# A binary convolution in Winograd form: image 0's sign planes, the place of the transform and of the sums

### What does this kernel compute?

```python
xn = batch_norm(group_norm(x))                    # statistics over all 16 images
t = where(xn > 0, 1, -1)                          # signs
c_sum = sum(clip(xn, -1, 1) * t, axis=channels)   # per pixel: sum of min(|xn|, 1)
y = conv3x3(t, conv_w) + conv_b                   # 256 -> 256 channels
beta_map = (box3x3(c_sum) + b) / (box3x3(count) + b)
out = x + y * beta_map
```

### Which lines change?

For image 0, ScalarE takes the signs of all four groups and VectorE writes T and T8 from them in f16; the earlier path, in which VectorE normalised image 0 and took the sums from that, is gone. For all images, the plane with factor 4 is written by VectorE from T and no longer by ScalarE. The transform of a group stands one group later in the sequences of ScalarE and VectorE, and on VectorE ahead of `mid` and `ends`; `finish` stands three groups behind instead of two. `quarter_sums`, `boxed`, `beta_map`, the loads, the stores and the row load of the sums stand at other places. TensorE's first block of products runs channel half by channel half. Waits and buffers are adapted (not all of it is shown; `normalized` and `first_sum` are removed, `sign` keeps two buffers of u).

```diff
-            def image(n, ahead=None, prep=True, first=False):
+            def map_store(n):
                 sp.wait_ge(bm_ready, n + 1)
                 sp.dma_start(map_rows[n].rearrange("(r w) -> r w", w=W), bm[:, :]).then_inc(bm_stored, 16)
                 sp.wait_ge(bm_stored, 16 * n + 16)
-                map_load(n, 0)
-                if not first:
-                    store(n - 1, 2)
+
+            def image(n, ahead=None):
+
+                store(n - 1, 0)
+                crow_load(n)
+                store(n - 1, 1)
                 if ahead is not None:
                     load(n, ahead, 0)
-                map_load(n, 1)
-                if not first:
-                    store(n - 1, 3)
+                map_store(n)
+                map_load(n, 0)
                 if ahead is not None:
                     load(n, ahead, 1)
-                store(n, 0)
+                store(n - 1, 2)
+                map_load(n, 1)
                 if ahead is not None:
                     load(n, ahead, 2)
+                store(n - 1, 3)
+                if ahead is not None:
                     load(n, ahead, 3)
-                store(n, 1)
-                if prep:
-                    crow_load(n + 1)
-
-            for g in (1, 0, 3, 2):
+
+            for g in range(G4):
                 first_load(g)
...
             def planes(m, g):
                 s, h = 4 * m + g, g // 2
-                at_least(act, cq_done, s)
-                at_least(act, aq_done, s)
-                if by_vector(m, g):
-                    act.wait_ge(u1_ready, 1)
-                else:
-                    act.wait_ge(u_ready, 1 if isinstance(m, int) and s == 0 else s)
-                signs = u[:, int(by_vector(m, g)), h:h + HR + 2]
-                nc.scalar.activation(T[:, 30:60], signs, ACT.Relu, scale=2.0).then_inc(t_ready, 1)
-                nc.scalar.activation(T[:, 1:28:2], signs[:, 1:28:2], ACT.Relu, scale=4.0).then_inc(t_ready, 1)
-                act.wait_ge(t_ready, 3 * s + 1)
-                nc.scalar.activation(T8[:, :], T[:, 30:30 + HR], ACT.Copy, scale=4.0, bias=-3.0).then_inc(t_ready, 1)
+                act.wait_ge(cq_done, s)
+                act.wait_ge(aq_done, s)
+                act.wait_ge(u_ready, s + 1)
+                nc.scalar.activation(T[:, 30:60], u[:, g % 2, h:h + HR + 2], ACT.Relu, scale=2.0).then_inc(t_ready, 1)
...
-                if c == 1:
-                    act.wait_ge(abs_done, 4 * (m - 1) + g + 1)
-                    nc.scalar.activation(r[:, c, 0:HPX], r[:, c, 0:HPX], ACT.Relu, scale=-1.0, bias=1.0)\
-                      .then_inc(q_ready, 1)
+
+            def complement(m, h):
+
+                act.wait_ge(abs_done, 4 * m + 2 * h + 2)
+                nc.scalar.activation(r[:, 1, 0:HPX], r[:, 1, 0:HPX], ACT.Relu, scale=-1.0, bias=1.0)\
+                  .then_inc(q_ready, 1)
...
             act.wait_ge(scale_ready, 2)
             coefficients(0, 0)
             sign(0, 0, 0)
-            planes(0, 0)
-            planes(0, 1)
+            sign(0, 0, 1)
             sign(0, 0, 2)
-            planes(0, 2)
+            absolute(0, 0, 0)
+            absolute(0, 0, 1)
+            complement(0, 0)
+            sign(0, 0, 3)
             snapshot(0, 0, 0)
-            sign(0, 0, 3)
-            planes(0, 3)
+            absolute(0, 0, 2)
+            absolute(0, 0, 3)
+            snapshot(0, 1, 0)
             snapshot(0, 0, 1)
+            complement(0, 1)
             coefficients(1, 1)
             sign(1, 1, 0)
             planes(1, 0)
+            sign(1, 1, 1)
+            snapshot(0, 1, 1)
             channel_sums(0)
-            snapshot(0, 1, 0)
-            sign(1, 1, 1)
+            planes(1, 1)
+            snapshot(0, 2, 0)
             absolute(1, 1, 0)
-
-            def period(n, a, g):
-
-                if g == 0:
-                    coefficients(n + 1, 1 - a)
-                    sign(n + 1, 1 - a, 0)
-                planes(n + 1, g)
-                snapshot(n, g, 0)
-                if g < 3:
-                    sign(n + 1, 1 - a, g + 1)
-                for k in ((0,), (1,), (2, 3), ())[g]:
-                    absolute(n + 1, 1 - a, k)
-
-            planes(1, 1)
+            absolute(1, 1, 1)
+            complement(1, 0)
             sign(1, 1, 2)
-            absolute(1, 1, 1)
-            for g in (2, 3):
-                snapshot(0, g - 1, 1)
-                period(0, 0, g)
-            channel_sums(1)
+            snapshot(0, 2, 1)
+            planes(1, 2)
+            snapshot(0, 3, 0)
+            sign(1, 1, 3)
+            absolute(1, 1, 2)
+            absolute(1, 1, 3)
+            complement(1, 1)
             def image(n, a):
                 for g in range(G4):
                     snapshot(n - 1, 3, 1) if g == 0 else snapshot(n, g - 1, 1)
-                    period(n, a, g)
-                channel_sums(n + 1)
+                    planes(n, 3) if g == 0 else planes(n + 1, g - 1)
+                    if g == 0:
+                        channel_sums(n)
+                        coefficients(n + 1, 1 - a)
+                    snapshot(n, g, 0)
+                    sign(n + 1, 1 - a, g)
+                    for k in ((0,), (1,), (2, 3), ())[g]:
+                        absolute(n + 1, 1 - a, k)
+                        if k % 2:
+                            complement(n + 1, k // 2)
...
-            def products(n, a, g, planes, done):
+            def products(n, a, g, planes, done, by_channels=False):
                 h, co = g // 2, g % 2
-                for bank, k in enumerate(planes):
-                    for i, (ci, digits, dx) in enumerate(TERMS):
-                        lo, hi = max(0, 1 - dx), W - max(0, dx - 1)
-                        last = nc.tensor.matmul(
-                            by_row(acc[:, g % 2, bank, 0:N])[:, :, lo:hi],
-                            U[:, ci, digits, k, dx, co * P:(co + 1) * P],
-                            by_row(V[:, a, ci, VPLANE[k], h])[:, :, lo + dx - 1:hi + dx - 1],
-                            start=(planes is FIRST and i == 0),
-                            stop=(planes is THIRD and i == len(TERMS) - 1), skip_group_check=True)
+                for part in range(CT if by_channels else 1):
+                    if by_channels:
+                        pe.wait_ge(v_ready, part + 1)
+                    for bank, k in enumerate(planes):
+                        for i, (ci, digits, dx) in enumerate(TERMS):
+                            if by_channels and ci != part:
+                                continue
+                            lo, hi = max(0, 1 - dx), W - max(0, dx - 1)
+                            last = nc.tensor.matmul(
+                                by_row(acc[:, g % 2, bank, 0:N])[:, :, lo:hi],
+                                U[:, ci, digits, k, dx, co * P:(co + 1) * P],
+                                by_row(V[:, a, ci, VPLANE[k], h])[:, :, lo + dx - 1:hi + dx - 1],
+                                start=(planes is FIRST and i == 0),
+                                stop=(planes is THIRD and i == len(TERMS) - 1), skip_group_check=True)
                 last.then_inc(done, 1)
-            def first(n, a, g):
+            def first(n, a, g, by_channels=False):
                 at_least(pe, y03_done, 4 * n + g - 1)
...
-            def image(n, a, prep=True):
+            def image(n, a):
                 for g in range(G4):
                     if g % 2 == 0:
                         pe.wait_ge(v_ready, 4 * n + 2 + g)
                     first(n, a, g)
+                    if g == 0:
+                        quarter_sums(n, 0)
+                        quarter_sums(n, 1)
+                    if g == 1:
+                        boxed(n)
                     third(n - 1, 1 - a, 3) if g == 0 else third(n, a, g - 1)
-                    if g == 0:
-                        boxed(n)
                     second(n, a, g)
...
-            pe.wait_ge(v_ready, 2)
-            first(0, 0, 0)
+            first(0, 0, 0, by_channels=True)
+            first(0, 0, 1)
             second(0, 0, 0)
+            third(0, 0, 0)
+            second(0, 0, 1)
             quarter_sums(0, 0)
             quarter_sums(0, 1)
-            first(0, 0, 1)
-            third(0, 0, 0)
-            second(0, 0, 1)
             pe.wait_ge(v_ready, 4)
-            for g in (2, 3):
-                first(0, 0, g)
-                third(0, 0, g - 1)
-                if g == 2:
-                    boxed(0)
-                second(0, 0, g)
-                quarter_sums(1, g - 2)
+            first(0, 0, 2)
+            third(0, 0, 1)
+            boxed(0)
+            second(0, 0, 2)
+            first(0, 0, 3)
+            third(0, 0, 2)
+            second(0, 0, 3)
             with pe.Fori(0, (NI - 2) // 2) as i:
                 image(2 * i + 1, 1)
                 image(2 * i + 2, 0)
-            image(NI - 1, 1, prep=False)
+            image(NI - 1, 1)
             third(NI - 1, 1, 3)
...
```

(200 more changed lines are left out.)

### What did one profiled run look like?

How to read it: one execution, slowest core, us unless ns; L and a number is a source line. 1 busy time by engine, 2 the same in 40 slices (tenths; PEclk the granted TensorE clock), 3 DMA queues, 4 the chain that set the end, 5 groups by cost and what they waited for, 6 DMA issues and landing times. The chain is left out here.

```text
span 1008.0 us, 13578 instructions
## 1 busy us (share of the span) xinstructions
PE 794.8 (79%) x4714; PEld 461.8 (46%) x4714; DVE 783.8 (78%) x1202; ACT 617.5 (61%) x535; POOL 107.2 (11%) x98
## 2 busy tenths in 40 slices
PE   0000000688699999999999999999999999999996
PEld 0000000344355555555555555555555555555553
DVE  7999997967486869696868786877778787878634
ACT  0232004696378686868686868686868686868311
POOL 0694000001000000000101000000000000000000
PEclk9999999899799999999999999999999999999999
DMA  9999971109686969696969696969696978777586
GB/s 356 365 369 353 396 305 66 67 16 278 174 258 181 295 155 295 175 292 170 300 162 294 183 275 187 271 193 270 200 260 196 258 205 247 229 223 192 129 225 159
DMA packets 45843, 232.42 MB, mean 231 GB/s; under 512 B 9089, under 2 KB 9217, under 8 KB 45569
## 3 DMA queue, kind: packets, MB, share of 16 engines
q1 hardware_dynamic: 36032, 181.43, 49.3%
q0 software_dynamic: 9072, 50.58, 26.7%
q10 hardware_dynamic: 720, 0.18, 0.1%
HBM read 180.39 MB, written 51.78 MB: 230 GB/s over the span
## 5 line engine op out<-in xcount | busy, mean ns | idle before, releaser
L506 PE MATMUL acc<-V,U 128*128 128x385 f16 (+1 forms) x4608 | 781.5, 332 | 25.8 <-DVE V L705 18.4
L506 PEld LDWEIGHTS acc<-V,U 128*128 128x128 f16 x4608 | 449.2, 98 | 341.8 <-issue 30.3
L404 ACT ACTIVATE sn<-acc,inv_s 128x784 f32<-128x784 f32 x128 | 116.0, 906 | 118.6 <-PE acc L506 116.8
L308 POOL DMA_DIRECT2D y<-x x63 | 54.7, 868 | 852.0 <-DVE y L804 839.5
L804 DVE SCALAR_TENSOR_TENSOR y<-y,vec,bmap 128x1568 f32<-128x1568 f32 (+1 forms) x65 | 117.8, 1813 | 1.9 <-DMA bmap<-map_rows 0.2
L361 ACT ACTIVATE u<-xb,ab 128x1624 f16<-128x1624 f32 x63 | 109.3, 1735 | 2.9 <-ACT ab L349 2.7
L375 ACT ACTIVATE T<-u 128x1680 f16<-128x1680 f16 x64 | 102.2, 1596 | 6.7 <-DVE D L698 5.0
L385 ACT ACTIVATE r<-xb,ab 128x1568 f32<-128x1568 f32 x60 | 99.6, 1686 | 0.0
L476 PE MATMUL csum<-mv,cst 128*128 128x32 f32 x2 | 0.6, 396 | 122.4 <-DVE mv L605 122.4
L378 ACT ACTIVATE T<-T 128x1568 f16<-128x1568 f16 x64 | 95.8, 1496 | 0.0
L776 DVE SCALAR_TENSOR_TENSOR ds<-sn 128x784 f32<-128x784 f32 x64 | 62.2, 971 | 41.2 <-ACT sn L404 41.2
(11 more groups left out here) (95 smaller groups left out, 470.0 us busy)
## 6 DMA issues: line engine op xcount, KB each, us to landing
xb<-x SPq DMA_DIRECT2D x64, 812.0 KB, 10.0
y<-x POOLq DMA_DIRECT2D x63, 784.0 KB, 9.5
out<-y SPq DMA_DIRECT2D x63, 784.0 KB, 7.3
y<-x SPq DMA_DIRECT2D x32, 784.0 KB, 6.5
bmap<-map_rows SPq DMA_DIRECT2D x32, 784.0 KB, 7.7
xb<-x SPq DMA_DIRECT2D x28, 784.0 KB, 6.4
V<-w_t SPq DMA_DIRECT2D x2, 1152.0 KB, 7.1
out<-y SPq DMA_DIRECT2D x2, 392.0 KB, 2.3
```

Source lines behind the costliest of these rows:

```text
L308: pool.dma_start(y[:, g], x_v[n, g % 2, g // 2], accum_op=ALU.add).then_inc(x_added[g], 16)
L404: nc.scalar.activation(sn[:, b, half], acc[:, b, :, 0:N], ACT.Copy, scale=inv_s[:, b:b + 1])\
L506: last = nc.tensor.matmul(by_row(acc[:, g % 2, bank, 0:N])[:, :, lo:hi], U[:, ci, digits, k, dx, co * P:(co + 1) * P], by_row(V[:, a, ci, ...
```

### What were the times without the change?

| what | value |
|---|---|
| median of three runs | 1013.5 us (1011.6 to 1018.82) |
| the profiled execution's own time | 1009.76 us |
| its span in the trace | 1008.0 us |
| PE busy | 794.8 us, 79% |
| DVE busy | 783.8 us, 78% |
| ACT busy | 617.5 us, 61% |
| PE's products (L506), 4608 matmuls | 781.5 us |
| mean granted TensorE clock | 0.986 |
| DMA, mean over the span | 231 GB/s |

### Faster or slower?

The kernel now needs 3.7% less time.

| what | before | after |
|---|---|---|
| median of the runs | 1012.55 us (1010.81 to 1018.82) | 976.38 us (975.99 to 977.14) |
| ratio, 95% interval | | 0.9633 [0.9591, 0.9675] |
| span of the profiled execution | 1008.0 us | 974.2 us |
| first product of TensorE | 178.03 us | 171.74 us |
| last product ends, about | 999.8 us | 965.7 us |

The account below looks back on a forecast made before the run. The prediction took TensorE to bound the kernel once it runs, with gains in the start and the waits: 5 + 6 + 8 + 6 + 3 = 28 us won, giving 985 us, range 971 to 1000.

Parts of the forecast that it names:

- TensorE bounds the loop: Steady state: TensorE sets the time, 12.0 us for a group of 72 matmuls, 769 us for 64 groups.
- the order of transform, middle and end rows: VectorE's order, transform first: if TensorE waits 0.8 us for accumulators at 58 groups, 46 us lost, 1032 us.
- The first block ends near 178.5 instead of 183.9: Start of image 0: planes on VectorE let the first block of products end earlier, 5 us won.
- 6 us for the wait for the first sums: Image 0: the wait for the first channel sums goes, with two groups' products now before it, 6 us won.
- 8 us for image 0's other waits: Image 0, groups 2 and 3: transforms no longer alternate with ScalarE, so they follow with hardly a wait, some 8 us.
- Of image 1's wait of 11.3 us for its box sum, 5 stay: Image 1: box sum a group later, but its row load stands behind a waiting store; 6 us won.
- 3 us in the loop: Steady state: later waits for the box sum, 4.2 us, mostly go as VectorE has room; 3 us won.

### Why was the prediction right, and what was off?

The kernel got faster mainly because TensorE, which bounds it, stands idle less: 9.2 us instead of 29.7 between its first product and its last. Besides it starts 6.3 us earlier, and its matmuls take 7.3 us less: about 3.5 in the fill (images 0 and 1, until the loop runs evenly), where they had run slowly behind long gaps, and 3.8 in the loop. By place, 18.5 us of the 34 in the traces lie in image 0, some 7.5 in image 1 and 8.1 in the loop.

Two causes are shown by runs. One is image 0's work: with its planes put back on ScalarE the changed kernel lost 8.6 us, and with the first block waiting for both channel halves it lost 3.1 us. What brought the rest of the 18.5 us no run separated. The other is the trip of the channel sums through memory, for which TensorE's box sum waits. With nothing changed but its place in SyncE's queue, ahead of two loads of 812 KB and a store, the kernel before took 996.94 us, ratio 0.9822 [0.9779, 0.9865]. That is about half of the whole gain by the medians, but 9.1 of the 34 us by the traces, because the trace of the kernel before is of one of its fastest executions and that of this kernel of its slowest. No run put the trip back to its old place in the changed kernel. The plane with factor 4, put back on ScalarE for images 1 to 15, changed nothing (976.79 against 976.38 us).

The forecast was 985 us in a range of 971 to 1000; 976.38 us was measured. Point by point:

- *TensorE bounds the loop, and the order of transform, middle and end rows will not hold it.* Right. From image 2 on, the changed kernel's TensorE waits once, 1.0 us in the last group.
- *The first block ends near 178.5 instead of 183.9.* Right: the snapshot that follows it began at 178.73. The estimate of half a microsecond for a plane in f16 was close: T took 0.60 us for 1,680 values, T8 0.56 us for 1,568. The Trainium skill, "VectorE: DVE Perf Modes", section "The perf-mode tier table", says that an operation of a tensor with constants reaches a higher rate on 16-bit data than one of two tensors. The trace agrees: the subtraction of two f16 tensors of 1,568 values took 0.97 us.
- *6 us for the wait for the first sums, and 8 us for image 0's other waits.* The sum held, the split did not. The start, the sums and the rest of image 0 were given 5 + 6 + 8 = 19 us, and 18.5 were measured; that the sum fits so well is partly luck. The 6 us are no term of their own: with image 0's sums moved alone in the kernel before, that wait fell from 6.2 to 2.6 us, the wait for the accumulators rose from 3.6 to 6.4, and the time did not change (ratio 0.9984 [0.9947, 1.002]). In the kernel before, ScalarE was busy 19.84 of the 20 us from 205 to 225; the wait that was taken away in front of this full engine came back behind it.
- *Of image 1's wait of 11.3 us for its box sum, 5 stay, because the load of the sums' row stands behind a store that waits for an accumulation.* The size was near (3.4 us stayed), the reason was half of it. With the row load put ahead of that store alone in the kernel before, the wait only fell to 9.5 us, since the first leg of the trip (to memory) took 14.9 us instead of 5.5 behind two loads of x. Ahead of those as well it fell to 3.7 us. The second leg (back from memory) then took 8.0 us instead of 1.5, because of GpSimd's adding transfers (they add x to the result through a queue of their own), for which the forecast had no term: in the first 4.6 us of it only their data moved. In the changed kernel image 2's loads are issued from 207.8 on, long before the trip at 237.4, and the box sum stands 48 matmuls, 8 us, later; which of these two does how much was not tried. In the changed kernel the first leg took 5.1 us, the first 2.4 of them with adding transfers under way.
- *3 us in the loop.* This is the mis-sized term. In the traces it is 8.1 us, 0.62 us an image. I counted only the listed waits for the box sum of 4.2 us. From image 2's box sum to image 15's TensorE's idle time fell from 4.4 us to nothing, but its busy time fell as well, from 636.96 to 633.19 us, for the same matmuls (3823 and 3824) at a granted clock of 1.00. Images of the kernel before with no listed wait at the box sum still took 49.05 us or so against 48.71; there the sums stop TensorE's stream of products in two places beside the box sum, after the change in one. That this is the reason is argued, not shown. The place of the row load alone is not: with the trip ahead of the loads and the store an image of the kernel before still took 49.24 us.
- *Not in the prediction at all: the clock.* In the kernel before the granted clock fell from the 2.4 GHz to the 1.2 GHz level behind each of three idle stretches in the fill (6.2, 3.6 and 11.3 us), and the products behind them were slow: 72 in 13.50 us instead of 12.13, 48 in 9.48 instead of 8.15. After the change it fell once, behind 3.4 us. This is a part of the 3.5 us by which the matmuls of the fill got shorter; how much, no run separated.

The medians moved by 36 us and the traces by 33.8. The kernel before scattered from 1008 to 1023 us over all its runs, the changed one from 976.0 to 977.1. Most of this scatter comes from the place of the row load: with it ahead of one store, and nothing else changed, ten runs of the kernel before took 1006.51 to 1008.29 us.

### What carries over to other kernels?

When a small transfer sits on a chain that the bounding engine waits for, look at what is issued next to it and not only at what it waits for: moving it ahead of two large loads and a store of its queue gave 1.8% of a kernel whose engines were not touched. Look at the other queues too: what then still held it was transfers issued by another engine. In the fill of a pipeline do not add up the waits of one engine; look for the engine that is busy all the time, and count how much earlier the first work of the next stage begins. Work taken from an engine with room in a loop that a third engine bounds brought nothing here (31.5 us of ScalarE's work); work taken from the same engine in the fill, where it was full, brought 8.6 us.

### What did the runs show of the hardware?

A transfer of 12 KB took 2.9 us behind one store of 784 KB, 5.5 us behind another in the kernel before, with adding transfers of GpSimd's queue still under way, and 14.9 us behind a store and two loads of 812 KB of the same queue. In the trace of the 14.9 us (issue at 242.61) the packets of the loads move from 244.1 to 251.2, and the row's 98 packets from 251.0 to 256.9, between packets of two adding transfers. Its second leg took 1.5 us with no adding transfer under way and 8.0 us with two. In the trace of the 8.0 us (issue at 245.41) only packets of the adding transfers move until the row's first packet at 250.1; the first packet of the loads that were issued 0.4 us behind the row comes after that, at 250.3. The Trainium skill, "DMA: Bandwidth & Descriptors", section "Queues, rings and completion order", says that a queue's transfers are taken in ring order by each DMA engine, and that the signal of an end lands only after every earlier write of that engine, across its queues. The 14.9 us agree with the ring order: the row came when the loads were through. Ring order within a queue does not tell of the 8.0 us, in which another queue went first.

The very first products were slow too, before and after the change (24 in 5.87 us; 12 in 4.08 us), while the rows show a granted clock of 1.00 there: from 178 to 180 us only 7 matmuls ran in the kernel before, as many as at 0.50 elsewhere. What held them the runs do not show.
